# Query quarters move to the end of the tile, output blocks behind the transposes, in the long half of an attention kernel

### What does this kernel compute?

```python
def _dequant_matmul(x, qw, scales):
    w = (qw.astype(jnp.float32) - ZERO) * jnp.repeat(scales, GS, axis=0)   # GS = 128
    return x @ w

h = _layernorm(x) * (1 + ca) + sa
q, k, v = (_dequant_matmul(h, qw, scales) for each, split in heads)
q, k = rope(q), rope(k)
scores = where(causal, einsum('bhqd,bhkd->bhqk', q, k) / sqrt(HD), min)
ctx = einsum('bhqk,bhkd->bhqd', softmax(scores), v)
x = x + ga * _dequant_matmul(ctx, qw_o, scales_o)
h = _layernorm(x) * (1 + cb) + sb
x = x + gb * (silu(h @ W_gate.T) * (h @ W_up.T)) @ W_down.T
```

### Which lines change?

For tiles of the long half (`query_last`), the query quarter no longer stands between the scores and the transposes, but at the very end of the tile. Output blocks come directly behind the transposes, one ahead of each product with V, and the rest behind the products. In a unit's last tile the block of PROJ now comes ahead of the block of CTX. VectorE takes the first block sum of such a tile ahead of the low parts, and the query sum behind everything of the tile (ScalarE takes quarter 0 one step later, behind the exponential). Nothing of the computation is added or removed.

```diff
--- before.py
+++ after.py
@@ -101,7 +101,7 @@
     if g + 1 == NKV and u == UNITS - 1:
         return {1: [("PROJ", "DVE")] * 2, 3: [("PROJ", "DVE")] * 2}.get(t, [])
     if t == 3:
-        return [("CTX", "DVE"), ("PROJ", "DVE")]
+        return [("PROJ", "DVE"), ("CTX", "DVE")]
     more = t == 2 or g + 1 == NKV
     return [("PROJ", "DVE")] * (2 if more else 1)
 
@@ -142,9 +142,14 @@
     return k - (1 if unit % HPG else HPG + 1) * KT
 
 
+def query_last(n):
+
+    return n // TPB % UNITS >= HPG
+
+
 def early_query(n):
 
-    return any(bank == "PROJ" for _, bank, _ in BLOCKS_AT.get(n, ()))
+    return not query_last(n) and any(bank == "PROJ" for _, bank, _ in BLOCKS_AT.get(n, ()))
 
 
 def proj_uses():
@@ -154,7 +159,7 @@
         query = [("Q", n // TPB + AHEAD_Q, n % TPB)] if n // TPB + AHEAD_Q < NU else []
         blocks = [("O", k, 0) for k, bank, _ in BLOCKS_AT.get(n, ()) if bank == "PROJ"]
         tokens = [("A", 2 * (n % TPB // 2) + i, 0) for i in range(2)] if n // TPB == NU - 1 and n % TPB in (0, 2) else []
-        uses += query + blocks + tokens
+        uses += (blocks + query if query_last(n) else query + blocks) + tokens
     return uses + [("O", k, 0) for k in range(TAIL_BLOCK, NBLOCKS) if TAIL_BANK[k - TAIL_BLOCK] == 7]
 
 
@@ -1188,11 +1193,14 @@
                 if n >= 2:
                     sums = [(k, bank) for k, bank, engine in BLOCKS_AT.get(n - 1, ()) if engine == "DVE"]
                     early = 1 if t == 3 or n % TILES == 0 else len(sums)
+                    front = 1 if query_last(n - 1) else 0
+                    for k, bank in sums[:front]:
+                        block_sum(k, BANKS[bank])
                     turn(n - 2, 0, 1)
-                    for k, bank in sums[:early]:
+                    for k, bank in sums[front:early]:
                         block_sum(k, BANKS[bank])
                     turn(n - 2, 1, 2)
-                    for k, bank in sums[early:]:
+                    for k, bank in sums[max(early, front):]:
                         block_sum(k, BANKS[bank])
                 if summed and not early_query(n - 1):
                     q_sum(w, kt, PROJ)
@@ -1480,10 +1488,13 @@
                 if n:
                     turn(n - 1)
                 parts = pv_parts(n)
-                between = len(parts) > 0 and len(blocks) > 1
+                last = query_last(n) and w < NU
+                between = len(parts) > 0 and len(blocks) > 1 and not last
                 for k, (side, j0, j1) in enumerate(parts):
                     if between and k == len(parts) - 1:
                         out_block_at(n, blocks[0][0], blocks[0][1])
+                    if last and k < len(blocks):
+                        out_block_at(n, blocks[k][0], blocks[k][1])
                     if k and unit == NU - 1:
                         wait_proj(pe, ("A", 2 * (t // 2), 0))
                         turn_out(2 * (t // 2), PROJ)
@@ -1491,14 +1502,16 @@
                 if unit == NU - 1 and parts:
                     wait_proj(pe, ("A", 2 * (t // 2) + 1, 0))
                     turn_out(2 * (t // 2) + 1, PROJ)
-                if w < NU and not early_query(n):
+                if w < NU and not early_query(n) and not last:
                     q_quarter_part(n)
                 for q in kv_quarters(n):
                     kv_quarter_part(g + 1, q)
                 if (u, t) in ((0, 3), (1, 1)):
                     turn_values(g, u)
-                for k, bank, _ in blocks[1 if between else 0:]:
+                for k, bank, _ in blocks[min(len(parts), len(blocks)) if last else 1 if between else 0:]:
                     out_block_at(n, k, bank)
+                if last:
+                    q_quarter_part(n)
                 if g == NKV - 1 and (u, t) in ((2, 2), (3, 2)):
                     for j in range(2):
                         pe.wait_ge(mod2_sums, (2 * (u - 2) + j + 1) * KT)
```

### What did one profiled run look like?

One profiled execution on the slowest core, in us unless ns is written; L12 is line 12 of the kernel. 1 busy time (PEld: TensorE's weight loads), 2 busy tenths in 40 slices (PEclk: granted clock), 3 DMA queues, 4 the chain that ended last, 5 costly groups with the idle time before them and its releaser, 6 DMA issues. The chain is left out here.

```text
span 1240.7 us, 19705 instructions
## 1 busy us (share of the span) xinstructions
PE 1133.2 (91%) x6624; PEld 939.1 (76%) x6624; DVE 928.3 (75%) x1583; ACT 619.9 (50%) x1353; POOL 730.6 (59%) x561
## 2 busy tenths in 40 slices
PE   3679999999999999999999999999987888699997
PEld 3368888788778887888788878887875677588786
DVE  6768787887888788878887888788888767644434
ACT  2356556645655565556555655565554434324121
POOL 3679657866786588658855886587666433211100
PEclk9889999999999999999999999999998999899999
DMA  6222211311221123112221222122243120222222
GB/s 212 68 52 86 77 52 43 89 57 52 54 84 52 51 61 87 51 43 78 77 58 29 78 79 59 40 67 75 55 125 86 34 53 10 89 73 64 69 72 93
DMA packets 46269, 84.80 MB, mean 68 GB/s; under 512 B 7308, under 2 KB 7564, under 8 KB 46172
## 3 DMA queue, kind: packets, MB, share of 16 engines
q1 hardware_dynamic: 46172, 83.55, 23.5%
HBM read 60.33 MB, written 2.23 MB: 50 GB/s over the span
## 5 line engine op out<-in xcount | busy, mean ns | idle before, releaser
L783 ACT CAST pT_hi<-ps 128x512 fp32r<-128x512 f32 (+3 forms) x384 | 173.1, 483 | 254.9 <-PE ps L1293 191.6
L972 DVE TENSOR_TENSOR pT_lo<-ps,pT_hi 128x512 fp32r<-128x512 f32 (+3 forms) x384 | 210.3, 550 | 62.3 <-ACT pT_hi L783 60.4
L788 ACT ACTIVATE probs<-ps,neg_max 128x256 f32<-128x256 f32 (+7 forms) x256 | 192.7, 753 | 53.7 <-DVE neg_max L977 53.3
L925 DVE SCALAR_TENSOR_TENSOR acc<-ps,s_cols,acc 128x512 f32<-128x512 f32 x225 | 165.6, 746 | 62.9 <-PE ps L1367 62.7
L977 DVE TENSOR_REDUCE neg_max<-ps 128x1 f32<-128x256 f32 (+7 forms) x256 | 190.4, 744 | 20.6 <-PE ps L1284 20.6
L1332 PE MATMUL ps<-pT_hi,v_hi 128*128 128x256 f32 x640 | 194.0, 303 | 1.1 <-DVE acc L925 0.2
L1334 PE MATMUL ps<-pT_hi,v_lo 128*128 128x256 f32 x640 | 180.3, 282 | 0.0
L1333 PE MATMUL ps<-pT_lo,v_hi 128*128 128x256 f32 x640 | 179.9, 281 | 0.0
L1293 PE MATMUL ps<-ident,probs 128*128 128x128 f32 x1152 | 171.3, 274 | 4.0 <-DVE pT_lo L972 4.0
L648 POOL TENSOR_TENSOR ctx_lo<-ctx_full,ctx_hi 128x512 fp32r<-128x512 f32 x63 | 81.5, 1294 | 129.9 <-ACT ctx_hi L806 129.6
L942 DVE SCALAR_TENSOR_TENSOR q_raw<-ps,s_cols,q_raw 128x512 f32<-128x512 f32 x192 | 142.7, 743 | 19.7 <-PE ps L1257 18.7
(11 more groups left out here) (196 smaller groups left out, 2451.7 us busy)
## 6 DMA issues: line engine op xcount, KB each, us to landing
w_int<-in_wjobs SPq DMA_DIRECT2D x80, 256.0 KB, 2.6
gates<-q_raw SPq DMA_DIRECT2D x128, 128.0 KB, 2.3
z<-r_scratch SPq DMA_DIRECT2D x63, 256.0 KB, 3.4
raw<-in_ffn SPq DMA_DIRECT2D x28, 384.0 KB, 3.0
k_sined<-k_raw SPq DMA_DIRECT2D x32, 128.0 KB, 2.9
pT_hi_place<-in_x SPq DMA_DIRECT2D x3, 1024.0 KB, 10.2
out<-acc SPq DMA_DIRECT2D x8, 256.0 KB, 3.0
ctx_hi_place<-in_wmod SPq DMA_DIRECT2D x1, 1024.0 KB, 5.5
```

Source lines behind the costliest of these rows:

```text
L783: act.copy(turned_parts(n, j0, nj)[0], chunk_view(n, c, nj)).then_inc(turn_hi, 1)
L788: act.activation(probs_view(n), scores_view(n), ACT.Exp, bias=neg_max[:, n % 2:n % 2 + 1], scale=-1.0, accum_out=row_sum[:, unit % 2, t:t ...
L925: dve.scalar_tensor_tensor(out=out_sums(k), in0=bank, scalar=out_scale(k), in1=out_sums(k), op0=ALU.mult, op1=ALU.add).then_inc(block_summ ...
L972: dve.tensor_tensor(lo, chunk_view(n, c, nj), f32(hi), ALU.subtract).then_inc(turn_lo, 1)
```

### How fast was the old version?

| what | value |
|---|---|
| time, median of 3 (lowest to highest) | 1243.99 us (1242.82 to 1245.06) |
| time of the profiled execution, its span | 1242.6 us, 1240.7 us |
| PE busy | 1133.2 us (91%) |
| DVE busy | 928.3 us (75%) |
| ACT busy, POOL busy | 619.9 us (50%), 730.6 us (59%) |
| one long half (588 to 660 us), PE busy | 16.50 + 17.70 + 17.14 + 17.70 of 72 us |
| the same, DVE busy | 14.56 + 14.59 + 14.62 + 14.69 of 72 us |
| granted clock there | 1.00 |

### Faster or slower?

Run time went down by 0.91%.

| kernel | time, median (lowest to highest) | ratio to before, 95% interval | profiled execution, span |
|---|---|---|---|
| before | 1244.43 us (1242.82 to 1245.06) | | 1242.6, 1240.7 us |
| after | 1232.84 us (1229.09 to 1233.97) | 0.9909 (0.9886 to 0.9933) | 1229.09, 1227.2 us |

The change makes the kernel 0.9% faster, by about 11 us. The page of the changed kernel: busy time of each engine, then the clock granted to PE in 40 slices. The lines of code after the change have moved: L1264 is the first matmul of a query quarter, L1374 that of an output block, L1292 the mask matmul that ends the scores; on DVE L930 is the block sum, L947 the query sum, L977 the low part; on ACT L788 is the cast of turned probabilities.

The account below looks back on a forecast made before the run. TensorE was taken as the bound in the long half. Unit terms summed to 0.25 us slower per group, about 2 us over 8 groups, giving 1246 us (1234 to 1258), with chances 0.37 faster, 0.16 within 0.2%, 0.47 slower.

Parts of the forecast that it names:

- one group multiplied by eight: Long half: unit losses and wins sum to 0.25 us slower per group, about 2 us slower over 8 groups.
- the same waits on the bank, moved: Bank PROJ in the long half: it still has two users in a tile, so waits move rather than vanish.
- The ceiling: Long half: TensorE is busy 69 of 72 us, so at most about 3 us per group, 24 us, can be won.
- the last tile of a unit: Only the CTX block (0.46 us) hides a 1.5 us chain: about 0.55 us wait, in place of 0.67 or nearly none.
- The second tile of unit 4: No products with V hide the block's sum before the quarter: 1.0 us of wait in place of 0.78.
- The third tile: Third tile of a unit in the long half: gains 0.35 us, as its query quarter no longer waits.
- The first tile: First tile of a unit: VectorE arrives late from two block sums and the query sum, costing 0.25 us more.
- The forecast's figures for the units: Per group: unit 4 loses 0.5 us, units 5 and 6 win 0.3 each, unit 7 loses 0.35.
- The way to the other side: VectorE keeps up better, products hide block sums outside last tiles, most listed waits go: about 1233 us; no separate chance given.

### Why was the forecast wrong?

The forecast was 1246 us, 1234 to 1258, with slower as the likelier side. Measured were 1232.8 us, 0.9% faster.

**The main cause.** 7.9 us of the 12.6 us by which the attention became shorter (from the mask matmul that ends its first tile's scores to that of the last tile's) come from the last three units of the last group, tiles that have no query quarter, and there from one move on VectorE: the first block sum now runs ahead of the low part of the turned probabilities. The low part waits for ScalarE's cast, the cast for the products with V, and the next output block for the block sum, so the block stood up to 2.06 us. With this move alone, in those units alone, the kernel before took 1234.3 us (0.9939, 0.9924 to 0.9955), and the three units 44.9 us in place of 52.5; with the old order put back there alone, the changed kernel took 1240.5 us, and the three units 50.7 us in place of 44.6. Most of the rest, 5.1 us, comes from the six middle groups, 0.85 us each.

**The step that failed: one group multiplied by eight.** The forecast summed 0.25 us slower for a middle group and took it eight times. It read the change as "the same waits on the bank, moved", and did not look at the last group, whose long half has two output blocks per tile, in most tiles both on the bank PROJ. The ceiling was wrong for the same reason: 3 us of idle time per group, 24 us in all, came from a long half in the middle; the last group's long half alone had 11.3 us (74.65 less 63.37 busy). The trace before hints at this: on its page PE is at 8 tenths in the three slices of that half (31 to 33, counted from 0), where it is at 9 in the middle groups, and its list of waits has output blocks held by a block sum, 10.2 us in only 8, of which seven are in that half and one right behind it.

**The clock was left out.** In the last group's last three units PE made the same 283 matmuls in 44.88 us of busy time at a granted clock of 0.97 before, and in 42.87 us at 1.00 after: 2.0 of the 7.9 us. The other 5.9 us are idle time that went (7.65 to 1.76 us). The clock's part doesn't follow from the waits alone: when the block sum was put back behind the low part, the idle time came back (7.63 us) but the clock stayed at 1.00. The Trainium skill's page "TensorE: Matmul & The Clock Gate" (Part 1: The HAM clock gate) lists two states of the array's clock, 1.2 GHz for an idle array and 2.4 GHz for a busy one. The traces agree on the levels, with 0.57 granted over the 4 us behind one 2.06 us wait and 0.63 us for a matmul that takes 0.39 at full clock.

**The waits inside a middle group: mechanism right in the main, sizes off.** That the waits move rather than vanish was right: PE's idle time in such a group was 4.55 us before and 4.71 after. In the last tile of a unit the forecast had a wait of 0.55 us; measured were 0.70, 0.37 and 0.39 us in units 5, 6 and 7 of one group, and the last tiles of units 4 and 6, which had not waited before, became slower by 0.38 and 0.36 us. The second tile of unit 4 waited 0.84 us, for an estimate of 1.0. The third tile was to gain 0.35 us, as its quarter no longer waits, and gained 0.39 in each of units 5 to 7. But the quarter's new place was not needed for that: with VectorE's order changed alone and the quarter where it was, the tile gained 0.34 us, because the block sum that the quarter waited for no longer stood behind a low part. The first tile was to lose 0.25 us for late sums on VectorE: in units 5 to 7 it stayed within 0.06, and only unit 4's lost, 0.38. The forecast said unit 4 +0.5, units 5 and 6 -0.3 each, unit 7 +0.35; measured were +0.78, -0.47, 0.0 and -0.48: +0.25 forecast, -0.17 measured for the four. The forecast's figures for the units don't follow from its own figures for the tiles: for unit 6, 0.25 more in the first tile, 0.35 less in the third and 0.55 more in the last make +0.45 and not -0.3, which would have made the group 1.0 us slower.

**A tile not looked at: the first of the next group.** It fell from 4.61 to 3.94 us, 0.67 us in each of seven groups, the greatest part of the 0.85 us that a middle group won. Before, the second half of its transposes waited 0.40 us for a low part that stood behind a query sum and a block sum on VectorE. With the low parts moved ahead of both block sums in that step alone, the tile took 4.28 us, half of the gain; the rest fits the query sum, which the change puts last, but that was argued from the traces only and is not shown.

**The way to the other side was named with the wrong reason.** It gave 1233 us if products hid every block sum outside a unit's last tile and most waits on query and block sums went. The measured time is that of this way by luck, as those waits did not go: over the kernel, the waits of quarters and blocks for these sums took 39.0 us before and 39.3 after, and quarters waited 23.3 us for block sums where they had waited 5.2. TensorE's new order with VectorE's old one took 1337.3 us (1.0769), so the part of the change that its name speaks of is a loss without the order of VectorE behind it; and the early sum alone, with the blocks still at the tile's end, cost each middle group 0.9 us, so that this kernel took 1239.7 us (0.9988, 0.9975 to 1.0002).

### What carries over to other kernels?

Read a reordering once for each engine, and on each engine ask of every instruction what the one ahead of it waits for: a sum that is ready can be held by a low part that waits, through a third engine, for the very tile at hand. Cut two traces at an instruction that every tile has and compare tile by tile, above all the first and the last group, before a middle group's sum is multiplied. And where the order of one engine and the place of its inputs in another engine's order belong together, move both: here either alone cost time in the middle groups.

### What did the runs show that was not expected?

- A wait of about 2 us in a busy stretch can cost more than itself, but does not always. With TensorE's new order and every block sum behind the low part, 18 tiles of the middle groups had the same wait of 2.06 us. Behind 11 of them the granted clock fell (0.57 over 4 us behind one) and the tile took 6.67 to 7.88 us; behind the other 7 it stayed at 1.00 and the tile took 6.3 us, where the changed kernel takes 4.05.
- Idle time in a profile can miss a wait. A middle group became 0.85 us shorter while PE's idle time in it rose by 0.16 us: ends of matmuls are modelled, and a short wait behind one is counted as busy. The distance between the starts of two matmuls shows it.
- The Trainium skill's page "TensorE: Matmul & The Clock Gate" has, in the table at its head, strict first-in first-out queues for ScalarE, VectorE and GpSimd. The traces agree for VectorE: a block sum whose input was there stood from about 994.7 to 997.0 us behind a low part that waited for ScalarE.
- The attention's stretches repeat closely: in one trace the six middle groups lie within 0.15 us of each other (3 us in the slowest kernel, whose clock falls in some groups more than in others), and two kernels that differ only in the last group agree in the ones ahead to 0.05 us in the mean. Effects of 0.3 us per group can be read there that a whole time, with its spread (1237.76 to 1244.87 us for the kernel before, beside the experiments), hides.
